# Maxima matmuls on four row strips, issued as a quad at the end of the slot

## The chip, the cores and the metric

The kernel runs on one core of a Trainium2 chip. The metric is the device time of one execution in microseconds: 3066.04 us, the median of three runs (3063.66 to 3067.19).

## The reference

Sixteen sequences of 512 tokens with 128 features pass through four residual layers: attention A, a mixture of experts, attention B, the same mixture of experts. Both attentions have 16 heads of dimension 8; only A has a bias that depends on the distance of query and key.

```python
scores = jnp.einsum('bhqd,bhkd->bhqk', q * scale, k)
scores = scores + position_bias * 8.0          # attention A only
attn = jax.nn.softmax(scores.astype(jnp.float32), axis=-1)
ctx_out = jnp.einsum('bhqk,bhkd->bhqd', attn, v)
...
x = x + attention_a(layernorm(x))
x = x + ffn(layernorm(x))                      # top 2 of 8 experts, 128 -> 512 -> 128
x = x + attention_b(layernorm(x))
x = x + ffn(layernorm(x))
```

## The kernel before

Everything runs in phases, one after another: loading, attention A (tiles named `aa_`), experts, attention B (`ab_`), experts. The change is in the attention phase, which is one function for both; `x_sb` holds all tokens on chip.

**Work of one batch.** A batch is one sequence. For each head and each of four tiles of 128 positions there are two score matmuls. The first kind (L510, into `a_ps`, four banks) has queries on partitions; VectorE takes the maximum of each row (L750, two tiles at a time, a pair). The second kind (L518, into `b_ps`, two banks) has keys on partitions and adds minus the row's maximum as three extra rows of the contraction; ScalarE takes the exponential from it (L589) into `probs`. In attention A GpSimd multiplies the exponentials near the diagonal by a table (L625, L627). The value products (L494) sum the exponentials times the values, four heads side by side on four column strips, into `o_ps`. To keep the precision of single precision at the speed of bfloat16, q and k are each split in three bfloat16 parts, and the nine products of parts are stacked as 72 rows of the contraction in `q_stack` and `k_stack`. The parts reach their rows by way of DRAM (L385, L388); both stacks have two buffers.

**Steps and slots.** A step has sixteen slots, one per head. In step s the stage `front` projects batch s+2, stage `A` finds the maxima of batch s+1, stage `B` computes scores, exponentials and value products of batch s, and stage `tail` finishes batch s-1. Two steps make one turn of a hardware loop; the first three and the last four steps stand outside it. In a slot TensorE issues, for each of four tiles, one matmul of stage A and one of stage B in turn. A group of value products stands behind the second tile, in slots 0, 4, 8 and 12 behind the fourth.

**The spare bank.** All other matmuls (transposes, projections, output) write one PSUM bank, `spare`. `SPARE_USES` says at the end of which slot each stands on TensorE. `use_spare` makes it wait for `spare_free`, until the use before it has been read; readers wait for `spare_full`. `SCALAR_SIDE` and `VECTOR_SIDE` say behind which tile (ScalarE) or which pair (VectorE) of a slot the readers stand. TensorE has no other order than this written one, and a matmul that waits holds back all behind it.

**Two waits set the pace.** A score matmul of stage B waits for the exponential two tiles earlier (two banks). A pair of stage A matmuls waits for the reduction of the same pair in the slot before:

```python
if c % 2 == 0:
    wait(pe, max_taken, st.at(lambda s: PAIRS * (s + 1) + 2 * slot + c // 2 - 1))
```

## Time and profile before

| | |
|---|---|
| median of three runs | 3066.04 us |
| span of the profiled execution | 3065.2 us |
| mean granted TensorE clock | 0.917 |
| TensorE matmul busy | 2544.0 us (83%) |
| VectorE busy | 1969.0 us (64%) |
| ScalarE busy | 1729.2 us (56%) |
| GpSimd busy | 1144.2 us (37%) |
| moved by DMA | 205.59 MB, mean 67 GB/s |

The profiled execution has no time of its own beside its span; the median of the runs is 0.8 us above it. The shares are means over five phases with different limits. The two attention phases take up about 1.9 ms of the 3.07 ms. The span of an instruction starts when it starts and ends when its result is written, so matmuls that follow each other closely overlap in the records: the distance between two starts tells what one costs. Granted clock is a share of 2.4 GHz; its two levels are 1.0 and 0.5.

### The profile page before, as it was taken

How to read it: one execution, taken by the hardware profiler on the slowest of the kernel's cores; microseconds unless marked ns; L12 is line 12 of the kernel's file. 1: busy time of each engine (PE TensorE's matmuls, PEld its weight loads, DVE VectorE, ACT ScalarE, POOL GpSimd, SP SyncE). 2: the span in 40 equal slices, each digit the busy share in tenths (PEclk: the TensorE clock that was granted, in tenths of full speed). 3: DMA queues.
4: the chain of work that ended last, by engine and by line, in shares of the span. 5: the costliest groups of instructions: out<-in, count | busy, mean ns of one | idle time of the engine just before them, and what ended most of it. 6: DMA issues, size and time to landing. Idle time of an engine off the chain costs nothing. (4 is left out here: it accounts for less than half of the span.)

```text
span 3065.2 us, 56977 instructions
## 1 busy us (share of the span) xinstructions
PE 2544.0 (83%) x15144; PEld 1266.7 (41%) x15145; DVE 1969.0 (64%) x3815; ACT 1729.2 (56%) x3979; POOL 1144.2 (37%) x1180
## 2 busy tenths in 40 slices
PE   1499999999999865899806999999999997499983
PEld 0123223323333254888701333333333324488872
DVE  3588788888798453233376887787788864432244
ACT  0167667667677623565502767777667774165651
POOL 2156556556555527470751100100001000665246
PEclk9899999999999967999956999999999997599996
DMA  7221111221121022231313121221221202133234
GB/s 188 74 58 61 51 58 47 63 58 47 54 57 53 2 74 81 88 110 57 100 35 83 56 63 51 61 60 48 65 58 49 63 17 62 56 103 96 76 85 116
DMA packets 251546, 205.59 MB, mean 67 GB/s; under 512 B 45200, under 2 KB 230640, under 8 KB 251376
## 3 DMA queue, kind: packets, MB, share of 16 engines
q1 hardware_dynamic: 235008, 170.35, 19.8%
q0 software_dynamic: 16384, 33.59, 3.5%
q14 instruction: 106, 0.87, 0.1%
q8 instruction: 48, 0.79, 0.1%
HBM read 128.23 MB, written 73.62 MB: 66 GB/s over the span
## 5 line engine op out<-in xcount | busy, mean ns | idle before, releaser
L750 DVE TENSOR_REDUCE ab_row_max<-ab_a_ps 128x2 f32<-128x1024 f32 x512 | 619.6, 1218 | 170.8 <-PE ab_a_ps L510 165.9
L589 ACT ACTIVATE aa_probs<-aa_b_ps 128x512 f32<-128x512 f32 x1024 | 558.2, 598 | 301.5 <-PE aa_b_ps L518 298.6
L750 DVE TENSOR_REDUCE aa_row_max<-aa_a_ps 128x2 f32<-128x1024 f32 x512 | 616.5, 1214 | 135.8 <-PE aa_a_ps L510 115.1
L589 ACT ACTIVATE ab_probs<-ab_b_ps 128x512 f32<-128x512 f32 x1024 | 557.9, 598 | 258.3 <-PE ab_b_ps L518 255.4
L625 POOL TENSOR_TENSOR aa_probs<-aa_probs,aa_band 128x576 f32<-128x576 f32 x256 | 360.3, 1407 | 404.8 <-ACT aa_probs L589 404.6
L1293 ACT ACTIVATE f_hiddenT<-f_up_ps,f_small_cols 128x128 f32<-128x128 f32 x1192 | 340.9, 368 | 226.5 <-PE f_down_ps L1248 214.1
L510 PE MATMUL aa_a_ps<-aa_k_stack,aa_q_stack 96*128 96x512 bf16 x1024 | 403.9, 401 | 54.0 <-DVE aa_row_max L750 39.0
L518 PE MATMUL ab_b_ps<-ab_q_stack,ab_k_stack 99*128 99x512 bf16 x1024 | 394.6, 388 | 32.9 <-ACT ab_probs L589 28.6
L510 PE MATMUL ab_a_ps<-ab_k_stack,ab_q_stack 96*128 96x512 bf16 x1024 | 399.6, 397 | 23.9 <-DMA ab_q_stack<-ab_parts_q 14.3
L518 PE MATMUL aa_b_ps<-aa_q_stack,aa_k_stack 99*128 99x512 bf16 x1024 | 396.7, 390 | 17.6 <-ACT aa_probs L589 13.4
L1239 PE MATMUL f_up_ps<-f_xsT,f_w_now 128*128 128x128 f32 x2384 | 339.2, 287 | 25.3 <-DVE f_w_now L1439 22.9
L1168 POOL DMA_INDIRECT f_row_space<-results_dram,f_slot_of x256 | 245.9, 961 | 301.3 <-DMA results_dram<-f_ys 224.8
L1239 PEld LDWEIGHTS f_up_ps<-f_xsT,f_w_now 128*128 128x128 f32 x2384 | 301.0, 198 | 43.9 <-issue 28.6
L1248 PE MATMUL f_down_ps<-f_w,f_hiddenT 128*128 x2384 | 315.2, 276 | 3.6 <-ACT f_hiddenT L1293 3.6
L1150 POOL DMA_INDIRECT sorted_dram<-f_row_space,f_slot_of x256 | 251.4, 982 | 147.5 <-issue 77.4
L1248 PEld LDWEIGHTS f_down_ps<-f_w,f_hiddenT 128*128 128x128 f32 x2384 | 290.2, 192 | 4.7 <-issue 4.7
L1445 DVE TENSOR_TENSOR f_ys<-f_down_ps,f_b_rows 128x128 f32<-128x128 f32 x298 | 86.3, 290 | 311.1 <-PE f_down_ps L1248 310.5
L494 PE MATMUL aa_o_ps<-aa_probs,aa_v_aug 128*9 128x512 f32 x2048 | 275.5, 612 | 6.4 <-POOL aa_probs L627 4.1
L494 PE MATMUL ab_o_ps<-ab_probs,ab_v_aug 128*9 128x512 f32 x2048 | 273.6, 608 | 1.5 <-ACT ab_heads_raw L573 1.5
L1439 DVE COPY f_w_now<-f_w 128x512 f32 x298 | 133.2, 449 | 196.2 <-issue 98.3
L604 POOL TENSOR_TENSOR ab_rest<-ab_proj,ab_q_parts 128x512 f32<-128x512 f32 x16 | 18.5, 1157 | 632.5 <-ACT ab_q_parts L538 632.5
L510 PEld LDWEIGHTS aa_a_ps<-aa_k_stack,aa_q_stack 96*128 96x128 bf16 x1024 | 100.1, 100 | 322.8 <-issue 143.1
(235 smaller groups left out, 2450.3 us busy)
## 6 DMA issues: line engine op xcount, KB each, us to landing
f_xs<-sorted_dram SPq DMA_DIRECT2D x298, 64.0 KB
results_dram<-f_ys SPq DMA_DIRECT2D x298, 64.0 KB
aa_k_stack<-aa_parts_k SPq DMA_DIRECT2D x96, 192.0 KB
aa_q_stack<-aa_parts_q SPq DMA_DIRECT2D x288, 64.0 KB
ab_k_stack<-ab_parts_k SPq DMA_DIRECT2D x96, 192.0 KB
ab_q_stack<-ab_parts_q SPq DMA_DIRECT2D x288, 64.0 KB
f_w<-in_L_ffn_w SPq DMA_DIRECT2D x32, 256.0 KB, 6.1
aa_parts_q<-aa_q_parts SPq DMA_DIRECT2D x16, 384.0 KB, 2.3
```

The lines of the kernel that those rows point to most:

```text
L494: last = nc.tensor.matmul(o_ps[32 * j:32 * j + V_COLS, :], v_aug[which][:, c, h, :], probs[:, h % (2 * GROUP), c, :], start=(c == 0), stop ...
L510: last = nc.tensor.matmul(a_ps[:, c, :], q_stack[1 - par][0:A_ROWS, slot, c * P:(c + 1) * P], k_stack[1 - par][0:A_ROWS, slot, :], start=T ...
L518: nc.tensor.matmul(b_ps[:, c % 2, :], k_stack[par][0:B_ROWS, slot, c * P:(c + 1) * P], q_stack[par][0:B_ROWS, slot, :], start=True, stop=T ...
L589: nc.scalar.activation(probs[:, slot % (2 * GROUP), c, :], b_ps[:, c % 2, :], ACT.Exp).then_inc(exp_done, 1)
L625: nc.gpsimd.tensor_tensor(first, first, table, ALU.mult)
L750: nc.vector.reduce_max(row_max[:, TILES * slot + 2 * i:TILES * slot + 2 * i + 2], a_ps[:, 2 * i:2 * i + 2, :], AX.X).then_inc(max_taken, 1)
L1150: nc.gpsimd.indirect_dma_start(out=xs_dram[c % 2], in_=x_norm[:, CHUNK_START[c] + t, :], in_offset=None, out_offset=bass.IndirectOffsetOnA ...
L1168: nc.gpsimd.indirect_dma_start(out=result(c, i, t), out_offset=None, in_=ys_dram[c % 2], in_offset=bass.IndirectOffsetOnAxis(ap=slots(c, i ...
L1239: last = nc.tensor.matmul(up_ps[:, parity, span], w1_now[:, parity, span], xsT[:, parity, :], start=True, stop=True)
L1248: last = nc.tensor.matmul(down_ps[:, parity, 0:EMBD], hiddenT[:, parity, f * P:(f + 1) * P], w2_sb[:, bass.ds(e, 1), f, :].rearrange("p o ...
L1293: last = nc.scalar.activation(hiddenT[:, parity, span], up_ps[:, parity, span], ACT.Relu, bias=b1_cols[:, bass.ds(e, 1), f])
L1439: nc.vector.tensor_copy(w1_now[:, parity, :], w1_sb[:, bass.ds(e, 1), :].rearrange("p o n -> p (o n)")).then_inc(w1_ready, 1)
```

## The change

The kernel keeps its phases, stages, slots and the score matmuls of stage B. It changes, in both attention phases:

- Maxima. Stage A uses 24 rows of contraction (three products of parts; 28 in attention A, with the constant of the bias) instead of 96. `q_strip` and `k_strip` hold four heads on four strips of 32 partitions. `maxima_scores` issues four matmuls, one per head of a group and for one tile of queries, as a quad into the four banks of `a_ps`. The quad stands at the end of the slot, behind the fourth score matmul and ahead of the spare use. `reduce_max` still takes two banks at a time.
- Head sums. Two groups of four heads share one accumulation in `o_ps` (18 columns of `v_pairs` instead of 9), so there are two sets of transposes and two copies a step instead of four. `SPARE_USES` has ten entries instead of twelve.
- GpSimd normalizes x, adds the bias of the output and splits the maxima in parts. VectorE only reads the maxima, negated, into `max_negated`. ScalarE copies v.
- `VECTOR_SIDE` no longer has pairs: all side work of a slot stands behind both its reductions. `SCALAR_SIDE` stands one tile earlier. v is projected one step later.
- The stacks have one buffer each; q's parts are stored to DRAM threefold, so that six transfers load half a stack instead of twelve. Eight transfers a step load the strips, which have two buffers.

```diff
--- before.py
+++ after.py
...
 SPARE_USES = [
-    (1, "xT", "front"), (2, "max_hi", "B"), (3, "q", "front"), (4, "heads2", "tail"), (5, "k", "front"),
-    (6, "heads3", "tail"), (7, "v", "front"), (8, "outT", "tail"), (9, "max_lo", "A"), (10, "y", "tail"),
-    (12, "heads0", "B"), (14, "heads1", "B"),
+    (1, "xT", "front"), (2, "max_hi", "B"), (3, "q", "front"), (5, "k", "front"), (6, "heads1", "tail"),
+    (7, "v", "A"), (8, "outT", "tail"), (9, "max_lo", "A"), (10, "y", "tail"), (13, "heads0", "B"),
 ]
 
 
 SCALAR_SIDE = [
-    (2, 1, "xT", "front"), (4, 1, "q", "front"), (4, 3, "q_high", "front"), (5, 3, "q_mid", "front"),
-    (6, 1, "k", "front"), (6, 3, "k_high", "front"), (8, 1, "k_mid", "front"), (9, 1, "outT", "tail"),
+    (2, 0, "xT", "front"), (4, 0, "q", "front"), (4, 2, "q_high", "front"), (5, 2, "q_mid", "front"),
+    (6, 0, "k", "front"), (6, 2, "k_high", "front"), (8, 0, "k_mid", "front"), (8, 2, "v", "A"),
+    (9, 0, "outT", "tail"),
 ]
 VECTOR_SIDE = [
-    (0, 0, "normalize", "front"), (2, 1, "max_hi.0", "B"), (3, 0, "max_hi.1", "B"), (3, 1, "max_hi.2", "B"),
-    (4, 0, "max_hi.3", "B"), (4, 1, "heads2.0", "tail"), (5, 0, "heads2.1", "tail"), (6, 0, "v_aug", "A"),
-    (6, 1, "heads3.0", "tail"), (7, 0, "heads3.1", "tail"), (7, 1, "v", "front"), (9, 1, "max_lo.0", "A"),
-    (10, 0, "max_lo.1", "A"), (10, 1, "max_lo.2", "A"), (11, 0, "max_lo.3", "A"), (11, 1, "y.0", "tail"),
-    (12, 0, "y.1", "tail"), (12, 1, "heads0.0", "B"), (13, 0, "heads0.1", "B"), (13, 1, "y.2", "tail"),
-    (14, 0, "y.3", "tail"), (14, 1, "heads1.0", "B"), (15, 0, "heads1.1", "B"), (15, 1, "y.4", "tail"),
+    (3, "max_hi", "B"), (7, "heads1", "tail"), (10, "max_lo", "A"), (11, "y.0", "tail"), (12, "y.1", "tail"),
+    (13, "y.2", "tail"), (14, "heads0", "B"),
 ]
...
+                def load_strips(which):
+
+                    for j in range(GROUP):
+                        rows = slice(STRIP * j, STRIP * j + STRIP_ROWS)
+                        for strip, drams in ((q_strip, strip_dram[0]), (k_strip, strip_dram[1])):
+                            src = drams[which].rearrange("(g j d) t n -> j (d t) g n", j=GROUP, d=HEAD_DIM)
+                            sp.dma_start(strip[which][rows, :, :], src[j]).then_inc(strip_loaded, 16)
...
+                    if c == 0 and member == 0:
+                        pe.wait_ge(spare_free, st.at(lambda s: spare_index("v")(s - lag - 1)))
+
+                        wait(pe, heads_kept, st.at(lambda s: SUMS * (s - lag) + g))
                     for j in range(GROUP):
-                        h = GROUP * g + j
-                        last = nc.tensor.matmul(o_ps[32 * j:32 * j + V_COLS, :], v_aug[which][:, c, h, :],
+                        h = GROUP * quad + j
+                        first = h * PAIR_COLS + (V_COLS if member == 0 else 0)
+                        last = nc.tensor.matmul(o_ps[32 * j:32 * j + PAIR_COLS, :],
+                                                v_pairs[which][:, c, first:first + PAIR_COLS],
                                                 probs[:, h % (2 * GROUP), c, :],
-                                                start=(c == 0), stop=(c == TILES - 1))
+                                                start=(c == 0 and member == 0),
+                                                stop=(c == TILES - 1 and member == 1))
                     last.then_inc(pv_done, 1)
+                def maxima_scores(st, par, slot):
+
+                    g, c = slot // TILES, slot % TILES
+                    for j in range(GROUP):
+                        if j % 2 == 0:
+                            wait(pe, max_taken, st.at(lambda s: PAIRS * (s + 1) + 2 * slot + j // 2 - 1))
+                        rows = slice(STRIP * j, STRIP * j + strip_rows)
+                        last = nc.tensor.matmul(a_ps[:, j, :], q_strip[1 - par][rows, g, c * P:(c + 1) * P],
+                                                k_strip[1 - par][rows, g, :], start=True, stop=True)
+                        if j % 2 == 1:
+                            last.then_inc(a_full, 1)
 
                 def step(st, par, on):
                     for slot in range(SLOTS):
-                        if on("A") and slot % half == 0:
-                            pe.wait_ge(stack_loaded[slot // half], st.at(lambda s: 16 * per_half * (s + 2)))
+                        if on("A") and slot == 0:
+                            pe.wait_ge(strip_loaded, st.at(lambda s: 16 * per_strip * (s + 2)))
                         if on("B") and slot % half == 0:
+                            pe.wait_ge(stack_loaded[slot // half], st.at(lambda s: 16 * per_half * (s + 1)))
                             pe.wait_ge(max_stored[slot // half], st.at(lambda s: 16 * PARTS * (s + 1)))
                         for c in range(TILES):
-                            if on("A"):
-                                if c % 2 == 0:
-
-                                    wait(pe, max_taken, st.at(lambda s: PAIRS * (s + 1) + 2 * slot + c // 2 - 1))
-                                last = nc.tensor.matmul(a_ps[:, c, :],
-                                                        q_stack[1 - par][0:A_ROWS, slot, c * P:(c + 1) * P],
-                                                        k_stack[1 - par][0:A_ROWS, slot, :], start=True, stop=True)
-                                if c % 2 == 1:
-                                    last.then_inc(a_full, 1)
                             if on("B"):
 
                                 wait(pe, exp_done, st.at(lambda s: HEADS * TILES * s + TILES * slot + c - 1))
                                 nc.tensor.matmul(b_ps[:, c % 2, :],
-                                                 k_stack[par][0:B_ROWS, slot, c * P:(c + 1) * P],
-                                                 q_stack[par][0:B_ROWS, slot, :],
+                                                 k_stack[0:B_ROWS, slot, c * P:(c + 1) * P],
+                                                 q_stack[0:B_ROWS, slot, :],
                                                  start=True, stop=True).then_inc(b_full, 1)
 
                             if c == (TILES - 1 if slot % GROUP == 0 else 1):
                                 value_products(st, par, on, slot)
+                        if on("A"):
+                            maxima_scores(st, par, slot)
                         for at, what, stage in SPARE_USES:
...
+                def split_max(st, h):
+
+                    batch = (lambda s: s + 1) if h == 0 else (lambda s: s)
+                    base = lambda s: 8 * batch(s) + 4 * h
+                    wait(pool, max_stored[1 - h], st.at(lambda s: 16 * PARTS * (s + 1)))
+                    wait_apart(pool, max_read, st.at(lambda s: 2 * batch(s) + h + 1), passed)
+                    nc.gpsimd.tensor_copy(max_parts[:, 0, :], max_negated[:]).then_inc(max_chain, 1)
+                    pool.wait_ge(max_chain, st.at(lambda s: base(s) + 1))
+                    nc.gpsimd.tensor_tensor(max_rest[:], max_negated[:], max_parts[:, 0, :],
+                                            ALU.subtract).then_inc(max_chain, 1)
+                    wait_apart(pool, max_chain, st.at(lambda s: base(s) + 2), passed)
+                    nc.gpsimd.tensor_copy(max_parts[:, 1, :], max_rest[:]).then_inc(max_chain, 1)
+                    pool.wait_ge(max_chain, st.at(lambda s: base(s) + 3))
+                    nc.gpsimd.tensor_tensor(max_parts[:, 2, :], max_rest[:], max_parts[:, 1, :],
+                                            ALU.subtract).then_inc(max_chain, 1)
+
...
+                def read_max(st, what):
...
+                    wait(dve, max_chain, st.at(lambda s: 8 * batch(s) + 4 * h))
+                    dve.wait_ge(spare_full, st.at(spare_index(what)))
+                    nc.vector.tensor_scalar(max_negated[:], spare[0:half * TILES, 0:P], -1.0, None,
+                                            ALU.mult).then_inc(spare_free, 1)
+
+                    dve.wait_ge(spare_free, st.at(spare_index(what)))
+                    dve.sem_inc(max_read, 1)
+
...
+                def finish_heads(st, what):
+
+                    g = int(what[-1])
+                    rows = spare[:].rearrange("p (t j r) -> p t j r", t=TILES, j=GROUP)
+                    if g == 0:
+
+                        wait(dve, spare_full, st.at(lambda s: spare_index("outT")(s)))
+                    dve.wait_ge(spare_full, st.at(spare_index(what)))
+                    nc.vector.reciprocal(recip[:], rows[:, :, :, HEAD_DIM:PAIR_COLS:V_COLS]).then_inc(recip_ready, 1)
+                    dve.wait_ge(recip_ready, st.at(lambda s: SUMS * (s - g) + g + 1))
+                    for member in range(2):
+                        first = HEAD_DIM * GROUP * (2 * g + member)
+                        out = heads_out[:, :, first:first + 32].rearrange("p t (j d) -> p t j d", d=HEAD_DIM)
+                        last = nc.vector.tensor_tensor(
+                            out, rows[:, :, :, V_COLS * member:V_COLS * member + HEAD_DIM],
+                            recip[:, :, :, member:member + 1].broadcast_to([P, TILES, GROUP, HEAD_DIM]), ALU.mult)
                     last.then_inc(spare_free, 1)
...
-                                nc.vector.reduce_max(row_max[:, TILES * slot + 2 * i:TILES * slot + 2 * i + 2],
+                                g, c = slot // TILES, slot % TILES
+                                by_head = row_max[:].rearrange("p (h t) -> p h t", t=TILES)
+                                nc.vector.reduce_max(by_head[:, GROUP * g + 2 * i:GROUP * g + 2 * i + 2, c],
                                                      a_ps[:, 2 * i:2 * i + 2, :], AX.X).then_inc(max_taken, 1)
-                            for at, pair, what, stage in VECTOR_SIDE:
-                                if (at, pair) == (slot, i) and on(stage):
-                                    side(st, par, what)
+                        for at, what, stage in VECTOR_SIDE:
+                            if at == slot and on(stage):
+                                side(st, what)
 
```

TensorE in the loop, attention A, end of slot 3 and start of slot 4, before (`aa_a_ps` is stage A, `aa_b_ps` stage B, the one that reads `aa_w` is q's projection):

```order
L510 MATMUL aa_a_ps<-aa_k_stack,aa_q_stack 128x512 [waits aa_max_taken]
L66 REGISTER_ALU
L518 MATMUL aa_b_ps<-aa_q_stack,aa_k_stack 128x512 [waits aa_exp_done]
L510 MATMUL aa_a_ps<-aa_k_stack,aa_q_stack 128x512
L66 REGISTER_ALU
L518 MATMUL aa_b_ps<-aa_q_stack,aa_k_stack 128x512 [waits aa_exp_done]
L66 REGISTER_ALU
L458 MATMUL aa_spare<-aa_x_normT,aa_w 128x512 [waits aa_spare_free]
L66 REGISTER_ALU
L510 MATMUL aa_a_ps<-aa_k_stack,aa_q_stack 128x512 [waits aa_max_taken]
L66 REGISTER_ALU
L518 MATMUL aa_b_ps<-aa_q_stack,aa_k_stack 128x512 [waits aa_exp_done]
```

The same place after:

```order
L72 REGISTER_ALU
L580 MATMUL aa_b_ps<-aa_q_stack,aa_k_stack 128x512 [waits aa_exp_done]
L72 REGISTER_ALU
L564 MATMUL aa_a_ps<-aa_k_strip,aa_q_strip 128x512 [waits aa_max_taken]
L564 MATMUL aa_a_ps<-aa_k_strip,aa_q_strip 128x512
L72 REGISTER_ALU
L564 MATMUL aa_a_ps<-aa_k_strip,aa_q_strip 128x512 [waits aa_max_taken]
L564 MATMUL aa_a_ps<-aa_k_strip,aa_q_strip 128x512
L72 REGISTER_ALU
L512 MATMUL aa_spare<-aa_x_normT,aa_w 128x512 [waits aa_spare_free]
L72 REGISTER_ALU
L580 MATMUL aa_b_ps<-aa_q_stack,aa_k_stack 128x512 [waits aa_exp_done]
```

The matmuls of stage A no longer alternate with those of stage B; they stand together between the fourth score and q's projection.

VectorE, behind the two reductions of slot 2, before: reading of the upper heads' maxima in `aa_spare`, which q's projection waits for.

```order
L655 TENSOR_SCALAR aa_max_parts<-aa_spare 32x128 [waits aa_spare_full]
L749 REGISTER_ALU
L750 TENSOR_REDUCE aa_row_max<-aa_a_ps 128x2 [waits aa_a_full]
L658 ISA
L659 SCALAR_TENSOR_TENSOR aa_max_rest<-aa_spare,aa_max_parts 32x128 [waits aa_max_chain]
L749 REGISTER_ALU
L750 TENSOR_REDUCE aa_row_max<-aa_a_ps 128x2 [waits aa_a_full]
L663 CAST aa_max_parts<-aa_max_rest 32x128 [waits aa_spare_free]
```

After, from slot 3's first reduction on:

```order
L816 TENSOR_REDUCE aa_row_max<-aa_a_ps 128x2 [waits aa_a_full]
L813 REGISTER_ALU
L816 TENSOR_REDUCE aa_row_max<-aa_a_ps 128x2 [waits aa_a_full]
L72 ISA
L753 ISA [waits aa_max_chain]
L754 TENSOR_SCALAR aa_max_negated<-aa_spare 32x128 [waits aa_spare_full]
L813 REGISTER_ALU [waits aa_spare_free]
L816 TENSOR_REDUCE aa_row_max<-aa_a_ps 128x2 [waits aa_a_full]
```

Before, the last reading (L659) stands behind the first of slot 3's reductions, after the only reading (L754) behind the second.

VectorE in slot 7 after, with the reading of `heads1` that the projection of v at the end of slot 7 on TensorE waits for:

```order
L816 TENSOR_REDUCE aa_row_max<-aa_a_ps 128x2 [waits aa_a_full]
L813 REGISTER_ALU
L816 TENSOR_REDUCE aa_row_max<-aa_a_ps 128x2 [waits aa_a_full]
L767 REGISTER_ALU
L768 RECIPROCAL aa_recip<-aa_spare 128x32 [waits aa_spare_full]
L769 ISA
L773 TENSOR_TENSOR aa_heads_out<-aa_spare,aa_recip 128x4x32 [waits aa_recip_ready]
L773 TENSOR_TENSOR aa_heads_out<-aa_spare,aa_recip 128x4x32
L813 REGISTER_ALU
```

The reciprocal and both multiplications stand behind the two reductions of slot 7.

## Rows read from the trace of the kernel before

**Rows 1.** Busy time in windows: first and second attention, their middle stretches.
```profile
core 0: us, PE busy (x) PEld busy (x) DVE busy (x) ACT busy (x) POOL busy (x), PEclk, DMA share, GB/s
190.00:1085.00 895.00, 840.07 (x4586) 272.51 (x4580) 717.66 (x989) 614.27 (x1157) 509.61 (x548) 0.97 0.18 50
1700.00:2567.00 867.00, 832.68 (x4606) 270.72 (x4605) 661.56 (x996) 617.69 (x1164) 61.49 (x53) 0.98 0.18 52
```
**Rows 2.** The copies of the head sums: durations, first and last start (us).
```profile
L573 ACT COPY aa_heads_raw<-aa_o_ps x64: 587/592/592, 185.6 to 1084.7; 128x512 f32<-128x512 f32 x64
L573 ACT COPY ab_heads_raw<-ab_o_ps x64: 586/592/592, 1699.9 to 2567.0; 128x512 f32<-128x512 f32 x64
```
**Rows 3.** Timeline, second attention, slot 3: start us, us, engine, line, what.
```profile
1965.26 0.38 PE L518 MATMUL ab_b_ps<-ab_q_stack,ab_k_stack 99*128 99x512 bf16 x1
1965.29 0.27 DVE L659 SCALAR_TENSOR_TENSOR ab_max_rest<-ab_spare,ab_max_parts 32x128 f32<-32x128 f32 x1
1965.48 0.38 PE L510 MATMUL ab_a_ps<-ab_k_stack,ab_q_stack 96*128 96x512 bf16 x1
1965.68 1.08 ACT L589 ACTIVATE ab_probs<-ab_b_ps 128x512 f32<-128x512 f32 x2 [0.92 <-PE ab_b_ps L518]
1965.70 0.38 PE L518 MATMUL ab_b_ps<-ab_q_stack,ab_k_stack 99*128 99x512 bf16 x1
...
1965.90 1.23 DVE L750 TENSOR_REDUCE ab_row_max<-ab_a_ps 128x2 f32<-128x1024 f32 x1 [0.34 <-PE ab_a_ps L510]
1965.92 1.02 PE L458 MATMUL ab_spare<-ab_x_normT,ab_w 128*128 128x512 f32 x2
...
1966.78 0.38 PE L510 MATMUL ab_a_ps<-ab_k_stack,ab_q_stack 96*128 96x512 bf16 x1
```
**Rows 4.** Timeline of TensorE, second attention: transposes and a value group.
```profile
1984.09 0.66 PE L432 MATMUL ab_spare<-ident,ab_heads_out 128*128 128x128 f32 x4
1984.58 0.38 PE L510 MATMUL ab_a_ps<-ab_k_stack,ab_q_stack 96*128 96x512 bf16 x1
...
1985.24 0.38 PE L518 MATMUL ab_b_ps<-ab_q_stack,ab_k_stack 99*128 99x512 bf16 x1
1985.55 1.05 PE L494 MATMUL ab_o_ps<-ab_probs,ab_v_aug 128*9 128x512 f32 x8
1986.52 0.39 PE L510 MATMUL ab_a_ps<-ab_k_stack,ab_q_stack 96*128 96x512 bf16 x1
```
**Rows 5.** Timeline of TensorE at the loop's branch, second attention.
```profile
1953.52 0.61 PE L518 MATMUL ab_b_ps<-ab_q_stack,ab_k_stack 99*128 99x512 bf16 x1 [3.27 <-ACT ab_probs L589]
...
1954.91 1.89 PE L494 MATMUL ab_o_ps<-ab_probs,ab_v_aug 128*9 128x512 f32 x8
```
**Rows 6.** Busy time and clock in windows behind two gaps.
```profile
1953.50:1956.50 3.00, 2.98 (x11) 0.36 (x11) 1.23 (x1) 1.65 (x3) 0.00 (x0) 0.50 0.57 152
330.30:338.30 8.00, 6.62 (x21) 2.27 (x22) 4.55 (x7) 2.39 (x4) 0.31 (x1) 0.50 0.17 31
```
**Rows 7.** Instruction groups of VectorE in the second attention.
```profile
L750 DVE TENSOR_REDUCE ab_row_max<-ab_a_ps 128x2 f32<-128x1024 f32 x465 | 563.9, 1218 | 151.2 <-PE ab_a_ps L510 146.3 <-DVE mv_all L727 2.9
L700 DVE TENSOR_TENSOR ab_heads_out<-ab_spare,ab_recip 128x128 f32<-128x128 f32 x62 | 17.4, 280 | 0.2
L693 DVE RECIPROCAL ab_recip<-ab_spare 128x16 f32<-128x16 f32 x62 | 15.6, 251 | 26.0 <-PE ab_spare L432 26.0
```
**Rows 8.** Timeline, second attention: four exponentials, and the score released by the first.
```profile
1962.60 2.16 ACT L589 ACTIVATE ab_probs<-ab_b_ps 128x512 f32<-128x512 f32 x4 [0.39 <-PE ab_b_ps L518]
...
1963.25 0.39 PE L518 MATMUL ab_b_ps<-ab_q_stack,ab_k_stack 99*128 99x512 bf16 x1
```
**Rows 9.** Instruction groups of ScalarE and GpSimd.
```profile
L625 POOL TENSOR_TENSOR aa_probs<-aa_probs,aa_band 128x576 f32<-128x576 f32 x256 | 360.3, 1407 | 404.8 <-ACT aa_probs L589 404.6
...
L627 POOL TENSOR_TENSOR aa_probs<-aa_probs,aa_band 128x128 f32<-128x128 f32 x256 | 117.0, 457 | 0.0
...
L554 ACT ACTIVATE ab_proj<-ab_spare,ab_qk_bias 128x512 f32<-128x512 f32 x32 | 22.1, 691 | 8.2 <-PE ab_spare L458 8.2
```

More of the change, by code:

```diff
@@ L25 @@
 MAX_ROW = 96
-A_ROWS = MAX_ROW
 B_ROWS = MAX_ROW + PARTS
+STRIP = 32
+STRIP_TERMS = 3
+STRIP_ROWS = STRIP_TERMS * HEAD_DIM
 BAND = P + MAX_DISTANCE
@@ L384, in load_stacks @@
-                        q_rows = parts_dram[0].rearrange("(h d) j n -> d j h n", d=HEAD_DIM)
-                        sp.dma_start(k_stack[which][rows, heads, :], k_rows[:, heads, :]).then_inc(stack_loaded[h], 16)
-                        for j in range(PARTS):
-                            dst = q_stack[which][row + j:row + j + PARTS * (HEAD_DIM - 1) + 1:PARTS, heads, :]
-                            sp.dma_start(dst, q_rows[:, i, heads, :]).then_inc(stack_loaded[h], 16)
-                def store_max(which, h, count):
+                        rows = slice(i * PARTS * HEAD_DIM, (i + 1) * PARTS * HEAD_DIM)
```

339 lines of the change are left out of this document (175 added, 164 removed).

## The prediction

> **What bounds the kernel now.** I read the stage windows first, then the distances between like events, then a few microseconds of the timeline. In the two attention stages TensorE is busy 840 of 895 us and 833 of 867 us at a mean clock of 0.97 and 0.98, VectorE 718 and 662, ScalarE 614 and 618 [rows 1]. One batch passes in each trip through the sixteen slots, a step. The head sums are copied four times a step: 64 copies over 899.1 us and 867.1 us give 57.1 us a step in the first attention and 55.05 us in the second [rows 2].
>
> TensorE's own work explains that. Score matmuls start 0.22 us apart at full clock and the q projection takes 0.86 us from its start to the next one's [rows 3]. A group of value products starts 0.31 us after the last score and the next matmul follows 0.97 us later, so it adds 1.06 us; four transposes add 0.49 us [rows 4]. A step of before: 128 scores x 0.22 = 28.2; 16 value groups x 1.06 = 17.0; spare uses: q, k, v, y at about 0.86, six sets of transposes at 0.49 and two short ones of the maxima at a quarter of that, 6.6. Together 51.8 us. At each branch of the loop, once in two steps, everything stops for 3.27 us [rows 5], 1.6 a step. The clock then stands at 0.50 for some microseconds [rows 6], about 1.3 a step. The sum is 54.7 against 55.05: before, TensorE waits for almost nothing, and this way of counting is sound enough to use on the new order.
>
> **What the change takes from TensorE.** The 64 maxima matmuls of 96 rows (14.1 us a step) become 64 matmuls of 24 or 28 rows, four at a time on different row strips. No row of before shows four row strips together. The nearest are the value groups, four column strips together: two rounds of 512 columns in 0.97 us, with 0.09 us at the entry beyond a score's 0.22. One round by that is 0.22 + 0.1 + 0.1, and the quad loads four full sets of 128 weights: I take 0.5 us. Bounds: 0.3 us (a bare round) and 1.0 us (four in a row, 0.88, and the edges). The Trainium skill, "TensorEngine Tiling", Key Properties, says that a change of tiling mode drains TensorE. A score runs 0.38 us while scores start 0.22 us apart [rows 3], so a full drain would be 0.16 us, two per quad, and the quad would be 0.54 us instead of 0.42 before its weight loads: 2 us a step more. The value group's entry of 0.09 us speaks for less than that. The page "TensorE: Matmul & The Clock Gate", Part 3, gives 3.07 times for four row strips, by which the round would be 0.29 us: within my bounds.
> Eight-head sums save two sets of transposes and two copies (1.0 us on TensorE). The own work after: 64 x 0.22 = 14.1; 17.0; 16 x 0.5 = 8.0; spare uses 5.6. That is 44.7 us, 7.1 less than before.
>
> **What the new order makes TensorE wait for.** TensorE runs its matmuls in program order, and there is one spare bank, so each spare use waits until the one before is read. In the listing of slot 3, q's matmul waits for the maxima of the upper heads to be read. Before, VectorE reads them between its two reductions: the second reading began at 1965.29, 0.63 us ahead of q's start [rows 3]. Now the read stands behind both reductions of slot 3, and these can begin only after the quad of slot 3, which TensorE issues just ahead of q. So TensorE waits for a whole chain: second matmul of the quad 0.1, start of a reduction 0.42 after its matmul (1965.48 to 1965.90 [rows 3]), two reductions at 1.22 [rows 7], the read 0.27 (as at 1965.29), handovers 0.2. That is 3.4 us from the quad's start, 2.9 beyond its own 0.5. The same stands at slot 10 (y behind the read of the lower maxima): 2.9. At slot 7 (v behind heads1) the reading is a reciprocal of 0.25 and two multiplications of 0.28 [rows 7] with their handover: 3.6. Together 9.4 us a step, where before had none. Queued behind each are the next slot's scores, and behind those ScalarE's exponentials.
>
> **Waits for ScalarE.** Two score banks: score c needs exponential c-2. An exponential starts 0.42 us after its matmul (1965.26 to 1965.68 [rows 3]); four take 2.16 us, so one each 0.54, the first ends after 0.59 and releases TensorE 0.06 later [rows 8]. Before, the four maxima matmuls of a slot filled these waits; now they stand behind the fourth score and fill nothing. In a slot with the value group in the middle (12 of 16) the 1.06 us cover the exponential, and the quad covers most of the last two. In slots 0, 4, 8 and 12 the value group stands behind the fourth score: the first three intervals take 0.42 + 0.54 + 0.59 + 0.06 = 1.6 us instead of 0.66: 4 x 1.0. ScalarE's extra work, pieces of 0.6 to 0.7 (0.69 for q and k [rows 9]), stands between exponentials: of its eleven pieces about three lengthen such a slot by 0.65 (2.0), three lengthen a slot with the group in the middle by 0.55 (1.7), and the last exponentials of the others cost the next slot some 1.7 more. Sum 9.4; bounds 4 (the four slots alone) and 12.
>
> **VectorE and GpSimd.** VectorE's pair of reductions is 2.44 us in a slot of about 2.95, so it keeps up; its side work in slots 11 to 14 (about 4.4 us, against 0.5 spare a slot) makes the last quads late by about 1.1. GpSimd takes over the normalization, the split of the maxima and the bias; its multiplications are 1.41 + 0.46 = 1.87 us a head [rows 9], 30 us a step plus some 12. Value groups wait for the last head's: it ends about 1.9 us after the exponential, which costs 0.5 in slots 0 and 4 of the first attention, with the split 1.3 a step. The second has no such multiplications: none. Stacks loaded into a single buffer have half a step, over 25 us, for six transfers that the DMA engines, at a share of 0.18 [rows 1], can take; I count nothing.
>
> **Sum, second attention.** 44.7 own + 9.4 for the three reads + 9.4 for ScalarE + 1.1 for VectorE + 1.6 for the branch = 66.2 us. Then the clock. After the gap of 3.27 us the window 1953.5 to 1956.5 has clock 0.50, a value group takes 1.89 us, and the window 330.3 to 338.3, at a branch in the first attention, has 0.50 throughout [rows 5, 6]. The three new waits are about as long, three a step. At half clock 3 us lose 1.5 of work, 8 us lose 4; part is hidden, since TensorE would wait for ScalarE anyway. I take 1.2 each, 3.6 a step, so 69.8; bounds 0 and 12. First attention: + 1.3 for GpSimd, 71.1 or, with its longer stretches at half clock, 71.5.
> Fifteen steps of each phase hold both stages: 15 x (69.8 - 55.05) = 221 and 15 x (71.5 - 57.1) = 216. Steps at either end hold only one of them and keep their bounds (reductions, exponentials). The setup gains some memsets and small transfers, 5 us. The expert phases are untouched. 3065.2 (the profiled span; the runs' median is 0.8 more) + 442 = 3507; I say 3510.
>
> **Rivals.**
> A, the removed work counts and the reads are hidden: TensorE's 44.7 + 1.6 + 1.3, with VectorE's reductions just under it, about 48 us a step, 15 x (7 + 9) = 240 less: 2825. For it: TensorE is the bound and loses 7.1 us of work. Against it: the reads depend on the very quad ahead of the waiting matmul, so no engine can be early enough.
> B, strips one behind another (quad 1.0): + 0.5 x 16, less 3 that the ScalarE waits absorb, 5 a step, 150 in all: 3660.
> C, waits overlap more than I add them, or the clock holds: 62 to 66 us a step, so 7 to 10 more than before: 3270 to 3400. The reads alone with TensorE's own work and the branch give 55.7, just before's time; that is the point from which the sign turns, since any one of the ScalarE waits then makes it slower.
> D, the clock seldom returns to full: TensorE does useful work in only two thirds of the step. With 10 more a step, 80: 3800.
> E, no change: the waits of the reads eat the saved work exactly (55.7 above, no wait for ScalarE).
>
> **How the numbers follow.** Forecast 0.45 (own range 3400 to 3620); B 0.13; C 0.25; D 0.08; A 0.06; E 0.03. Range 3250 to 3690: it leaves out A and E, most of D and the edges. A measurement of this kernel tells about 0.2% from no change. Faster 0.06, same 0.03, slower 0.91.
>
> **What would show it.** In the new profile: TensorE gaps near 3 us ahead of q and y and near 3.6 us ahead of v, each released by VectorE, in each step; granted clock well under 0.97 in the attention windows, with half-clock stretches behind these gaps; head-sum copies (now two a step) about 35 us apart in the mean; maxima matmuls of a quad starting within 0.3 us when nothing holds them; VectorE idle ahead of its reductions, for TensorE. Wrong: gaps under 1.5 us there, which gives A or C; a quad over 0.9 us, which gives B; steps of 66 us at a clock near 1, which gives C.

## The result and the profile after

The changed kernel takes 3394.56 us (median of four runs, 3393.12 to 3400.14) against 3066.61 us for the kernel before (median of four, measured together with it): 1.106 times as long, 95% interval 1.103 to 1.108. It is slower by 328 us; the forecast was 3510, slower by 444. The profiled execution spans 3391.4 us.

The windows over the attention stages of the new profile (busy time by engine, then granted clock, share of the DMA engines and GB/s) answer to [rows 1]:

```profile
core 0: us, PE busy (x) PEld busy (x) DVE busy (x) ACT busy (x) POOL busy (x), PEclk, DMA share, GB/s
205.00:1240.00 1035.00, 854.29 (x4388) 235.39 (x4391) 589.45 (x728) 599.38 (x1122) 580.74 (x693) 0.84 0.31 74
1875.00:2890.00 1015.00, 845.09 (x4366) 230.92 (x4363) 588.76 (x727) 596.65 (x1119) 141.36 (x205) 0.85 0.32 75
```

TensorE is busy 83% of these windows instead of 94 and 96%, and its clock is 0.84 and 0.85 instead of 0.97 and 0.98. VectorE and ScalarE are busy less than 60% of the time: after the change no engine is the bound. The copies of the head sums, now two a step, give the length of a step as in [rows 2]:

```profile
L644 ACT COPY aa_heads_raw<-aa_o_ps x32: 587/592/592, 198.8 to 1243.2; 128x512 f32<-128x512 f32 x32
L644 ACT COPY ab_heads_raw<-ab_o_ps x32: 586/592/592, 1870.2 to 2895.1; 128x512 f32<-128x512 f32 x32
```

31 distances, two a step: 67.4 us in the first attention and 66.1 in the second, against 57.1 and 55.05. Fifteen steps of each at 10.3 and 11.1 us more are 320 of the 328 us. The code of the expert phases was not edited.

The timeline of the second attention shows where a step loses the time, end of slot 3 and start of slot 4 (start us, us, engine, line, what, in brackets the idle time before it and who ended it):

```profile
2240.49 0.63 PE L564 MATMUL ab_a_ps<-ab_k_strip,ab_q_strip 24*128 24x512 bf16 x4
2240.93 2.36 DVE L816 TENSOR_REDUCE ab_row_max<-ab_a_ps 128x2 f32<-128x1024 f32 x2 [0.24 <-PE ab_a_ps L564]
...
2243.20 0.27 DVE L754 TENSOR_SCALAR ab_max_negated<-ab_spare 32x128 f32<-32x128 f32 x1
2243.52 1.12 PE L512 MATMUL ab_spare<-ab_x_normT,ab_w 128*128 128x512 f32 x2 [2.40 <-DVE ab_max_negated L754]
...
2244.48 0.60 PE L580 MATMUL ab_b_ps<-ab_q_stack,ab_k_stack 99*128 99x512 bf16 x2
...
2244.90 0.60 ACT L658 ACTIVATE ab_probs<-ab_b_ps 128x512 f32<-128x512 f32 x1 [2.96 <-PE ab_b_ps L580]
...
2249.65 2.36 DVE L816 TENSOR_REDUCE ab_row_max<-ab_a_ps 128x2 f32<-128x1024 f32 x2 [6.18 <-PE ab_a_ps L564]
```

The quad starts at 2240.49. VectorE begins on it 0.44 us later, reduces both pairs in 2.36 us, and reads the maxima at 2243.20. Only then may q's projection start, 3.03 us after the quad. ScalarE waits 2.96 us for the next score, and VectorE 6.18 us for the next quad (the bracket of the last row). The two other places in the same step, v behind heads1 and y behind the lower maxima:

```profile
2259.66 0.40 PE L564 MATMUL ab_a_ps<-ab_k_strip,ab_q_strip 24*128 24x512 bf16 x4
...
2263.28 2.07 PE L508 MATMUL ab_spare<-ab_w,ab_x_normT 128*128 128x128 f32 x8 [3.23 <-DVE ab_heads_out L773]
...
2276.88 0.40 PE L564 MATMUL ab_a_ps<-ab_k_strip,ab_q_strip 24*128 24x512 bf16 x4
...
2279.91 2.08 PE L527 MATMUL ab_spare<-ab_w,ab_heads_outT 128*128 128x128 f32 x8 [2.63 <-DVE ab_max_negated L754]
```

The three gaps are 2.40, 3.23 and 2.63 us, each ended by VectorE. They are no chance of this step: TensorE's waits over the same stage show each of them 13 or 14 times (v, y and q in this order; us in total, times, longest):

```profile
PE ab_spare L508 <- DVE ab_heads_out L773: 45.2, 14, 3.2
PE ab_spare L527 <- DVE ab_max_negated L754: 36.5, 14, 2.6
PE ab_spare L512 <- DVE ab_max_negated L754: 31.1, 13, 2.4
```

Behind the gaps of v and y TensorE runs at half clock at once: v's eight matmuls take 2.07 us, where the value group of [rows 4] took 1.05 for eight. Behind the first gap the clock falls later: q's two matmuls still take 1.12 us, as long as without the gap (experiment 1), and two scores 0.60; the half-clock window below begins 1.9 us behind q's start. Two windows of the same step, ahead of the first gap and behind it:

```profile
2216.00:2240.00 24.00, 22.27 (x137) 5.51 (x137) 20.50 (x29) 18.07 (x34) 0.00 (x0) 1.00 0.26 49
2245.40:2252.00 6.60, 5.99 (x24) 0.77 (x24) 2.35 (x2) 3.75 (x8) 1.16 (x2) 0.50 0.02 4
```

Ahead of the gap the clock is 1.00, behind it 0.50.

### The profile page after: what moved, and what is told of

It reads as the page before. It is cut to its first block and busy times, and to the rows that moved or that the text cites. A ratio compares the mean times of both kernels' runs of the same rounds, so it can differ in the third digit from the quotient of the medians.

```text
span 3391.4 us, 56217 instructions
## 1 busy us (share of the span) xinstructions
PE 2589.7 (76%) x14892; PEld 1188.8 (35%) x14893; DVE 1758.8 (52%) x3240; ACT 1717.8 (51%) x3947; POOL 1318.4 (39%) x1535
## 5 line engine op out<-in xcount | busy, mean ns | idle before, releaser
L816 DVE TENSOR_REDUCE aa_row_max<-aa_a_ps 128x2 f32<-128x1024 f32 x512 | 602.0, 1220 | 444.0 <-PE aa_a_ps L564 443.3
L816 DVE TENSOR_REDUCE ab_row_max<-ab_a_ps 128x2 f32<-128x1024 f32 x512 | 602.0, 1220 | 433.6 <-PE ab_a_ps L564 432.8
L658 ACT ACTIVATE ab_probs<-ab_b_ps 128x512 f32<-128x512 f32 x1024 | 566.5, 598 | 452.9 <-PE ab_b_ps L580 449.5
L580 PE MATMUL aa_b_ps<-aa_q_stack,aa_k_stack 99*128 99x512 bf16 x1024 | 388.3, 435 | 59.2 <-ACT aa_probs L658 48.0
L550 PE MATMUL aa_o_ps<-aa_probs,aa_v_pairs 128*18 128x512 f32 x2048 | 311.2, 685 | 13.4 <-POOL aa_probs L740 12.0
L550 PE MATMUL ab_o_ps<-ab_probs,ab_v_pairs 128*18 128x512 f32 x2048 | 313.3, 689 | 1.0 <-ACT ab_probs L658 1.0
L694 POOL CAST ab_max_parts<-ab_max_negated 32x128 bf16<-32x128 f32 x32 | 9.0, 281 | 630.4 <-DVEq L758 548.1
L580 PEld LDWEIGHTS aa_b_ps<-aa_q_stack,aa_k_stack 99*128 99x128 bf16 x1024 | 92.1, 103 | 410.1 <-ACT aa_probs L658 343.7
L580 PEld LDWEIGHTS ab_b_ps<-ab_q_stack,ab_k_stack 99*128 99x128 bf16 x1024 | 91.6, 103 | 404.6 <-ACT ab_probs L658 336.8
L564 PE MATMUL aa_a_ps<-aa_k_strip,aa_q_strip 28*128 28x512 bf16 x1024 | 143.0, 431 | 34.2 <-DMA aa_k_strip<-aa_k_strip_dram 16.8
```

The lines of the kernel that those rows point to most:

```text
L550: last = nc.tensor.matmul(o_ps[32 * j:32 * j + PAIR_COLS, :], v_pairs[which][:, c, first:first + PAIR_COLS], probs[:, h % (2 * GROUP), c, ...
L564: last = nc.tensor.matmul(a_ps[:, j, :], q_strip[1 - par][rows, g, c * P:(c + 1) * P], k_strip[1 - par][rows, g, :], start=True, stop=True)
L580: nc.tensor.matmul(b_ps[:, c % 2, :], k_stack[0:B_ROWS, slot, c * P:(c + 1) * P], q_stack[0:B_ROWS, slot, :], start=True, stop=True).then_ ...
L658: nc.scalar.activation(probs[:, slot % (2 * GROUP), c, :], b_ps[:, c % 2, :], ACT.Exp).then_inc(exp_done, 1)
L816: nc.vector.reduce_max(by_head[:, GROUP * g + 2 * i:GROUP * g + 2 * i + 2, c], a_ps[:, 2 * i:2 * i + 2, :], AX.X).then_inc(max_taken, 1)
```

## The experiments

Each is an edit of the changed kernel, of that kernel with the early readings of experiment 1, or of the kernel before; the text says which. The changed kernel is 3394.6 us; the kernel before stood at 3069 to 3075 us in these runs.

**1. The three readings one slot earlier in VectorE's order.**

```diff
 VECTOR_SIDE = [
-    (3, "max_hi", "B"), (7, "heads1", "tail"), (10, "max_lo", "A"), (11, "y.0", "tail"), ...
+    (2, "max_hi", "B"), (6, "heads1", "tail"), (9, "max_lo", "A"), (11, "y.0", "tail"), ...
```

> The changed kernel with VectorE's three readings one slot earlier in its order: upper maxima behind the reductions of slot 2 instead of 3, heads1 behind those of slot 6 instead of 7, lower maxima behind those of slot 9 instead of 10. Nothing else moves. Theory R (the late readings hold TensorE): the three gaps of 2.40, 3.23 and 2.63 us, 8.3 us a step, go, and the half-clock stretches behind them mostly too, worth 2 to 4 us more. Steps of 54 to 56 us instead of 66 to 67, thirty of them: 3030 to 3100 us. Rival P (the place of the quad behind the fourth score costs by itself, since nothing fills the waits for ScalarE any more; the gaps only replace waits that would be there anyway): less than half of that, 3230 to 3390 us.

Measured: 2974.84 us, 0.968 of the kernel before (0.965 to 0.970), 420 us less than the changed kernel and 92 less than before the change. It is even below the range that theory R gave. The same place of its timeline:

```profile
2066.95 0.84 PE L564 MATMUL ab_a_ps<-ab_k_strip,ab_q_strip 24*128 24x512 bf16 x4
...
2067.72 1.12 PE L512 MATMUL ab_spare<-ab_x_normT,ab_w 128*128 128x512 f32 x2
...
2068.69 0.60 PE L580 MATMUL ab_b_ps<-ab_q_stack,ab_k_stack 99*128 99x512 bf16 x2
```

q starts 0.77 us after the quad, without an idle time ahead of it. The window over the second attention and the copies:

```profile
1665.00:2475.00 810.00, 733.47 (x4335) 199.53 (x4337) 582.59 (x723) 593.05 (x1112) 141.18 (x205) 0.97 0.40 94
```
```profile
L644 ACT COPY ab_heads_raw<-ab_o_ps x32: 585/593/593, 1653.8 to 2478.0; 128x512 f32<-128x512 f32 x32
```

The clock is back at 0.97, and a step takes 53.2 us (53.9 in the first attention). Rival P falls as an explanation of the loss: the quad still stands behind the fourth score here. (The 0.77 us are more than a quad alone takes, because its second pair of matmuls still waits for the reduction of the slot before.)

**2. and 3. One reading at a time.** Only the upper maxima early:

```diff
-    (3, "max_hi", "B"), (7, "heads1", "tail"), (10, "max_lo", "A"), (11, "y.0", "tail"), ...
+    (2, "max_hi", "B"), (7, "heads1", "tail"), (10, "max_lo", "A"), (11, "y.0", "tail"), ...
```

> The changed kernel with only the reading of the upper maxima one slot earlier (behind the reductions of slot 2); heads1 and the lower maxima stay late. Theory R: the waits add up, so one gap of 2.40 us and its half-clock stretch go: 2.4 to 3.7 us a step, 3280 to 3325 us. Rival P: under 1 us a step, 3365 us or more. If the clock needs all three gaps gone to recover, the gain is 2.4 or less, with two half-clock stretches a step left.

Measured: 3264.59 us, 1.063 of before (1.061 to 1.064); 130 us less than the changed kernel, 4.3 us for each of thirty steps. In its second attention the gap ahead of q is gone, while those of v and y are still up to 3.2 and 2.6 us long. Only heads1 early:

```diff
-    (3, "max_hi", "B"), (7, "heads1", "tail"), (10, "max_lo", "A"), (11, "y.0", "tail"), ...
+    (3, "max_hi", "B"), (6, "heads1", "tail"), (10, "max_lo", "A"), (11, "y.0", "tail"), ...
```

> The changed kernel with only the reading of heads1 one slot earlier (behind the reductions of slot 6), which v waits for in a gap of 3.23 us; both readings of maxima stay late. The upper maxima alone gave 130 us for a gap of 2.40, that is 4.3 us a step, 1.9 more than its gap. If every wait costs its gap and about 1.9 us of starting up again with its half clock: 5.1 us a step, 155 us faster, 3240. If the third wait is dearer than the others only by its length: the three together give 130 + 155 + 137 = 422, against 420 measured for all three. Rival, waits that cover for each other (VectorE's late side work is caught up in them): under 110 us here, 3285 or more.

Measured: 3213.59 us, 1.047 of before (1.045 to 1.050); 181 us less, 6.0 us a step, more than the 155 I expected. The two singles add to 311 us, which leaves 109 for the reading of the lower maxima out of 420 (that one was not run alone). So these two waits are not covered by the others, and each costs more than its gap: 4.3 for 2.40, 6.0 for 3.23. Whether all three add up exactly is not shown, since the third is only the remainder.

**4. How much of that is the clock.** Filler that adds zeros, ahead of the waits of v and y:

```diff
+                nc.vector.memset(fill_w[:], 0.0)
+                nc.vector.memset(fill_x[:], 1.0)
...
                         if on("A"):
                             maxima_scores(st, par, slot)
+                        if on("A") and on("B"):
+                            for _ in range({7: 13, 10: 10}.get(slot, 0)):
+                                for j in range(GROUP):
+                                    nc.tensor.matmul(o_ps[32 * j:32 * j + PAIR_COLS, :], fill_w[:, 0:PAIR_COLS],
+                                                     fill_x[:], start=False, stop=False)
```

> The changed kernel, readings late, with filler on TensorE just ahead of the waits of v (slot 7, 13 rounds) and y (slot 10, 10 rounds): each round four bfloat16 matmuls with zero weights on the four column strips, adding zeros to the open head sums, 0.22 us a round at full clock, so 2.9 and 2.2 us against gaps of 3.23 and 2.63. TensorE still may not go on before VectorE has read. What goes is only the idle time, so this prices the clock apart from the waits. Early readings gained 420 us (14 us a step), of which 8.3 are the gaps. Theory K (much of the rest is half clock): two of three half-clock stretches go, 2 to 3 us a step faster, 3300 to 3340 us, granted clock up from 0.84 to about 0.9. Rival D (the rest is ScalarE and VectorE starting empty behind each wait): no gain, 3390 us or a little more, whatever the clock does.

Measured: 3332.49 us, 1.085 of before (1.082 to 1.087), 62 us less than the changed kernel, though TensorE issues 23 rounds more in each step. The timeline at slots 7 and 10:

```profile
2232.97 2.98 PE L596 MATMUL ab_o_ps<-ab_fill_x,ab_fill_w 128*18 128x512 bf16 x52
2236.27 1.16 PE L512 MATMUL ab_spare<-ab_w,ab_x_normT 128*128 128x128 f32 x8 [0.32 <-DVE ab_heads_out L782]
...
2246.99 2.34 PE L596 MATMUL ab_o_ps<-ab_fill_x,ab_fill_w 128*18 128x512 bf16 x40
```
```profile
205.00:1240.00 1035.00, 888.63 (x5747) 241.91 (x5744) 602.52 (x821) 606.37 (x1136) 586.87 (x703) 0.90 0.33 77
1840.00:2850.00 1010.00, 875.09 (x5837) 242.88 (x5835) 603.04 (x751) 612.92 (x1148) 147.45 (x215) 0.93 0.33 80
```
```profile
L653 ACT COPY ab_heads_raw<-ab_o_ps x32: 586/592/592, 1854.9 to 2839.9; 128x512 f32<-128x512 f32 x32
```

v starts as late as before (3.30 us after the filler's start), but its eight matmuls now take 1.16 us instead of 2.07, and the clock in the windows is 0.90 and 0.93. That prices the clock: 62 us over two waits in thirty steps, 1.0 us each in the mean. The copies divide it: the second attention goes from 66.1 to 63.5 us a step, 1.3 us a wait, the first from 67.4 to 65.6, 0.9 a wait. It is at the low end of what theory K gave, and rival D, no gain at all, falls. More is left beyond gap and clock: if the first wait loses 1.0 by the clock like the mean of the other two, 0.9 of its 4.3 us remain. That this is the engines starting up empty behind the wait is my reading, not shown.

**5. The same mechanism in the kernel before.** One piece of VectorE's reading moved behind the second reduction of slot 3:

```diff
-    (0, 0, "normalize", "front"), (2, 1, "max_hi.0", "B"), (3, 0, "max_hi.1", "B"), (3, 1, "max_hi.2", "B"),
-    (4, 0, "max_hi.3", "B"), (4, 1, "heads2.0", "tail"), ...
+    (0, 0, "normalize", "front"), (2, 1, "max_hi.0", "B"), (3, 1, "max_hi.1", "B"), (4, 0, "max_hi.2", "B"),
+    (4, 1, "max_hi.3", "B"), (4, 1, "heads2.0", "tail"), ...
```

> The kernel before with one reading late: VectorE's second piece on the upper maxima, which frees the spare bank for q, stands behind the second reduction of slot 3 instead of the first (the pieces behind it move half a slot too). Theory R, the same mechanism in another kernel: q waits for the fourth maxima matmul's reduction, 0.42 + 1.22 + 0.27 + 0.1 = 2.0 us from that matmul's start instead of 0.44, so 1.6 us more a step in a kernel bound by TensorE: 30 steps, 3110 to 3130 us against 3075. Rival: TensorE has slack somewhere in the step that takes it up, no change within 0.3%.

Measured: 3114.30 us against 3068.89, 1.015 (1.013 to 1.017): 45 us, 1.5 a step, clear of the noise and near the 1.6 expected. q's projection, which started 0.22 us after the last score in [rows 3], now starts 1.67 us after it:

```profile
1998.10 0.38 PE L518 MATMUL ab_b_ps<-ab_q_stack,ab_k_stack 99*128 99x512 bf16 x1
1999.77 1.12 PE L458 MATMUL ab_spare<-ab_x_normT,ab_w 128*128 128x512 f32 x2 [1.28 <-DVE ab_max_rest L659]
```

**6. The place of the quad.** The quad at the start of the slot, the readings left late:

```diff
+                        if on("A"):
+                            maxima_scores(st, par, slot)
                         for c in range(TILES):
...
-                        if on("A"):
-                            maxima_scores(st, par, slot)
```

> The changed kernel with the quad of maxima matmuls at the start of the slot, ahead of the first score matmul, and VectorE's readings left late. Theory R: both reductions of the slot now run beside its scores and value group, so that the gaps ahead of q, y and v shrink to 0.3, 0.5 and 1.1 us: 54 to 57 us a step, 3030 to 3120 us. Rival P expects the same kernel to be clearly faster than the one with early readings alone, since the quad now fills a wait for ScalarE; R expects the two within 2% of each other.

Measured: 2997.41 us, 0.976 of before (0.974 to 0.978). The place alone cures the loss too, since both reductions of a slot then run beside its scores: in the second attention the gaps shrink to at most 0.5 us ahead of q and y and 0.9 ahead of v. It stays 23 us behind the early readings alone. And both edits together:

> Both edits: readings one slot earlier and the quad at the start of the slot. Theory R: with the readings out of the way the place of the quad is worth little, within 30 us of the early readings alone. Rival P: 60 us or more faster than the early readings alone (2 us a step).

Measured: 2970.00 us, 0.967 of before (0.965 to 0.969), 5 us from the early readings alone, and their runs overlap. Where no reading is late, the quad's place is worth nothing that was measured. Its place did matter, but only through the readings queued behind the reductions.

**7. Is the quad hidden?** The kernel with early readings, each quad issued twice:

```diff
+                    for again in range(2):
-                    for j in range(GROUP):
-                        if j % 2 == 0:
+                        for j in range(GROUP):
+                            if j % 2 == 0 and not again:
...
-                        if j % 2 == 1:
+                            if j % 2 == 1 and again:
```

> The kernel with early readings, and each quad issued twice in full (the second round writes the same values and gives the signals): 0.33 us more TensorE work a slot, 5.3 us a step. If TensorE's work is the bound of a step of 53 us: + 160 us, 3135. If the quad lies in the waits for ScalarE, as I reckoned when I forecast (up to about 1 us of quad and spare use free in a slot): only the slots with the value group last and those with a long spare use pay, 1 to 2.5 us a step, 3005 to 3050. If VectorE is the bound, + 0.

Measured: 3097.16 us, 1.010 of before (1.007 to 1.012), 122 us more than the early readings alone. The second round is cheaper than I had put it:

```profile
2101.23 0.61 PE L565 MATMUL ab_a_ps<-ab_k_strip,ab_q_strip 24*128 24x512 bf16 x8
2101.77 0.66 PE L485 MATMUL ab_spare<-ident,ab_heads_raw 128*128 128x128 f32 x4
```

Eight matmuls take 0.54 us, so the second round adds 0.22 us, 3.5 us a step. The copies of head sums give 57.1 us a step in the second attention, 3.9 more than with one round, and 56.0 in the first, 2.1 more. These make 93 of the 122 us; most of the rest, 22 us in the profiled executions, lies ahead of the first copy of each attention, and its cause is open. In the second attention all of the added work is paid: TensorE is not the bound by its busy time, yet a quad lies on the path. The run does not say by which way it is paid, since the second round gives the signals and so holds back VectorE's reductions by the same 0.22 us.

**8. The waits for ScalarE.** Early readings, and in the second attention the value group of slots 0, 4, 8 and 12 behind the second score:

```diff
-                            if c == (TILES - 1 if slot % GROUP == 0 else 1):
+                            if c == (TILES - 1 if slot % GROUP == 0 and biased else 1):
```

> The kernel with early readings, and in the second attention the value group of slots 0, 4, 8 and 12 behind the second score like in all other slots (the first attention keeps it last, for GpSimd). My forecast had 1.0 us of waiting for ScalarE in each such slot. If that is right: 4 us a step in the second attention, 15 or 16 steps, 2910 to 2915 us. If ScalarE's waits are already taken up elsewhere (the next slot waits less after such a slot): 0 to 1 us a step, 2960 to 2975.

Measured: 2927.99 us, 0.954 of before (0.953 to 0.956), 47 us less than the early readings alone. Its second attention:

```profile
1665.00:2425.00 760.00, 711.66 (x4341) 198.77 (x4344) 583.80 (x724) 595.09 (x1115) 141.14 (x205) 1.00 0.42 100
```
```profile
L644 ACT COPY ab_heads_raw<-ab_o_ps x32: 586/592/592, 1656.1 to 2428.4; 128x512 f32<-128x512 f32 x32
```

A step takes 49.8 us instead of 53.2: 3.3 us for four such slots, where I had 4.0. Part of that can be the clock, which rose from 0.97 to 1.00 with it.

**9. All that helped**, edits 1, 6 and 8 together:

> Everything that helped: readings one slot earlier, the quad at the start of the slot, and the value group of slots 0, 4, 8 and 12 behind the second score in the second attention. Early readings with the value group in the middle gave 2928; the quad's place gave 5 us where only the readings were early. If they add: 2920 to 2930. Rival: with the value group in the middle there is no long wait for ScalarE left that the quad at the end could lie in, so its place matters now: 2890 to 2910.

Measured: 2921.25 us, 0.952 of before (0.950 to 0.954), the fastest kernel here by its median, 148 us under the kernel before and 473 under the changed one. It lies 7 us below the kernel of experiment 8, but the intervals of their ratios to the kernel before overlap (0.950 to 0.954 and 0.953 to 0.956), so it says no more on the place of the quad than experiment 6 did.

## Why the prediction was right, and where a step of it missed

**The sign and its cause.** The forecast rested on three readings that VectorE makes behind the reductions of the quad which TensorE has just issued. The trace shows all three, in the places named, ended by the named instruction. Experiment 1 takes them away and the kernel becomes faster than before; experiment 6 takes them away in another way; experiment 5 puts one into the kernel before. That is the cause of the loss, shown from three sides.

**The terms, for a step of the second attention.** Forecast 69.8 us, measured 66.1.

| term | forecast | measured |
|---|---|---|
| TensorE's own work | 44.7 | 43.4: a quad adds 0.42, not 0.5; the rest as forecast |
| three readings, beyond the quad itself | 9.4 | 8.7: q, v and y start 3.03, 3.62 and 3.03 us after their quads, less 0.32 each for the quad |
| half clock | 3.6 | 3.9: 1.3 a wait, by experiment 4 in this attention |
| the halt at the loop's branch | 1.6 | 0 |
| ScalarE's and VectorE's waits | 10.5 | 10.1, what is left of 66.1 |

The quad where nothing holds it, in the changed kernel, between the fourth score and a transpose:

```profile
2256.30 0.39 PE L580 MATMUL ab_b_ps<-ab_q_stack,ab_k_stack 99*128 99x512 bf16 x1 [0.18 <-ACT ab_probs L658]
...
2256.62 0.39 PE L564 MATMUL ab_a_ps<-ab_k_strip,ab_q_strip 24*128 24x512 bf16 x4
...
2256.94 0.66 PE L485 MATMUL ab_spare<-ident,ab_heads_raw 128*128 128x128 f32 x4
```

It starts 0.32 us after the score and the next matmul 0.32 us after it, less the score's own 0.22: 0.42 in all. The half clock of the first wait was not measured and is taken like the two others. The last term of the table is a remainder, not a measurement, and that it comes so near is partly luck, as "Hiding of the quad" below shows. Experiment 1 checks the second and third term together: without the late readings a step of this attention is 12.9 us shorter (66.1 to 53.2), where the table has 8.7 + 3.9 = 12.6 and the forecast had 9.4 + 3.6 = 13.0. In the first attention it is 13.5 us shorter, where the same working gives 8.7 + 2.7 = 11.4; what the other 2 us are stays open.

**What missed: the halt at the branch.** I carried it over from [rows 5], once in two steps in every turn. In the new trace it is gone. Before, TensorE stood still at five branches of each attention, 2.9 to 3.9 us each (17.7 us in the first, 16.2 in the second, so 1.2 and 1.1 for each of fifteen steps, and not the 1.6 of my sum). After, its gaps above 1.9 us in both stages are the three readings and, late in the first attention, two waits for GpSimd. ScalarE shows it too: before, its copy at the head of the loop stood idle without anything in the profile that it waited for ("issue", 14.5 us); after, the same copy has only a wait for TensorE:

```profile
L573 ACT COPY ab_heads_raw<-ab_o_ps 128x512 f32<-128x512 f32 x64 | 37.9, 591 | 18.3 <-issue 14.5 <-PE ab_o_ps L494 3.8
```
```profile
L644 ACT COPY ab_heads_raw<-ab_o_ps 128x512 f32<-128x512 f32 x32 | 18.9, 592 | 3.7 <-PE ab_o_ps L550 3.7
```

My sum had 1.6 us a step for it, so 24 us of each attention's error are this term, and by [rows 6] a half-clock stretch every second step went with it. Together that is 48 of the 116 us by which the forecast was too high; the rest is the quad (taken 1.3 us a step too high), the readings (0.7 too high) and, in the first attention, part of the term for GpSimd. Why the halt went is open; that code loading is behind it was not tested. The transfers of kind "instruction" on one queue fell to about half (queue, packets, MB, share; before and after):

```profile
q14 instruction: 106, 0.87, 0.1%
```
```profile
q14 instruction: 57, 0.47, 0.0%
```

**The first attention.** Forecast 71.5, measured 67.4. Beside the branch I had 1.3 us for value groups that wait for GpSimd. The group of value products waits 12.0 us for GpSimd in the whole stage, 6.7 of them in two waits at its end (3.83 and 2.85 us), so in the other steps less than 0.4 each:

```profile
L550 PE MATMUL aa_o_ps<-aa_probs,aa_v_pairs 128*18 128x512 f32 x2048 | 311.2, 685 | 13.4 <-POOL aa_probs L740 12.0
```

**Hiding of the quad.** My working let about 1 us of quad and spare use per slot lie free in the waits for ScalarE. Experiment 7 contradicts that: in the second attention added rounds cost all of their time. The term for ScalarE came out near in sum all the same; its four slots with the value group last are worth 3.3 us (experiment 8) and not 4.0, and how the other 7 us divide was not measured. What I called waits for ScalarE may in part be TensorE standing in front of ScalarE, since each delays the other: a score's start delays an exponential, which delays the score two later.

**The rivals.** A (2825 us, the readings hidden) asked for what the dependence forbids; with that dependence gone (experiments 1 and 8) its step of 48 us is nearly reached at 49.8. The Trainium skill, "TensorE: Matmul & The Clock Gate", Part 3, gives 3.07 times for four row strips; here four matmuls of 24 rows take 0.32 us where four in a row take 0.88, 2.75 times, and a second round right behind costs 0.22, four times. B (the strips one behind another) falls by that. The Trainium skill, "TensorEngine Tiling", Key Properties, says that a change of tiling mode drains TensorE. Here the entry of the quad costs 0.10 us beyond a score's 0.22 and the exit 0.10, less than the 0.16 that I had estimated for a full drain, though not nothing. C (3270 to 3400 us) has the number: 3394.6 lies 5 us below my own range of 3400 to 3620 and inside C's. Its causes did not come: the clock did not hold, and the waits did not overlap, since each reading taken away gave more than its gap. D did not come: the clock was back at 1.00 ahead of the first gap of the step shown, and its mean stayed at 0.84 and 0.85.

## What to carry to other kernels

Where one bank serves many short uses, look at what stands ahead of each reader on its own engine. A reader queued behind work that depends on the matmul ahead of the waiting one makes a closed chain, which a faster engine shortens but does not hide: here three such chains a step cost 420 us, and moving three numbers in a table gave them back.
When a change groups work that was interleaved before, go through every reader and ask again what it is queued behind; the work that the grouping saved on the bounding engine (8.4 us a step of the second attention) was worth nothing until that was done.

## What I had not expected of the hardware

The first gap, 2.40 us of idle TensorE, has a window at half clock behind it; in [rows 5] it was 3.27 us. The loss by the clock is small beside the gap, 1.0 us for each, although the mean clocks of 0.84 and 0.85 say that TensorE ran at half clock for about 30% of the attention windows: much of what it did there stood between waits anyway (my reading, not tested). Filler of zeros, on 18 of 32 columns of each strip, raised the clock to 0.90 and 0.93 and paid for itself (62 us).
The halt at the loop's branch, there in each turn before, vanished with a change of the loop's body, for a reason that stays open. A second round of four strips right behind the first cost 0.22 us, just what one score matmul costs.
